# Node update of a four-layer graph network: W4 and its activations as float16 halves, b3 as a column

## The chip, the cores and the metric

The kernel runs on one core of one Trainium2 chip. The metric is the time of an execution in microseconds, the median of three runs.

## The reference

Four graph layers run one after the other on 10000 nodes with 512 features and 2500 edges. The change is in the third layer. In it, `agg` is the sum of the edges' messages at each node:

```python
def mish(x):
    return x * jnp.tanh(jax.nn.softplus(x))
u = mish(jnp.concatenate([x, agg], axis=-1) @ W3 + b3)
out = u @ W4 + b4
y = x + out
mu = jnp.mean(y, axis=-1, keepdims=True)
var = jnp.mean(jnp.square(y - mu), axis=-1, keepdims=True)
return (y - mu) * jax.lax.rsqrt(var + LN_EPS) * gamma + beta
```

Ahead of it, `x` is the layer-normalised and rectified state; its result is added to the unnormalised state. The sum is normalised and rectified again for the fourth layer.

## The kernel before

**Data.** Nodes are kept in 79 tiles of 128, in a slot order in which the 20 last tiles (the zone) hold all nodes that receive edges. The input of a layer lies in SBUF for all tiles at once (`slots`), turned (features on partitions), as two float16 halves: a high half and the remainder. A float32 product with such an operand is made of three float16 products (high x high, low x high, high x low), for which the weights are split in halves too.

**`prepare`** (lines 226 to 703) does this for the weights listed in `units` (line 133). It loads them into `slots`, VectorE reduces each to its largest magnitude (L590), a power of two per matrix is derived (`up`, its inverse `down`), and then ScalarE makes the high half (L439) and VectorE the low half (L629) in jobs of up to 2048 columns per partition; SP stores them. At the end of SP's queue stands the store of the edge selections. b4 and b3 are cut into three bfloat16 parts there (L646 to L652). W4 isn't among the units and stays float32.

**`edge_messages`** (L1799) goes over the 20 zone tiles. Its `totals` (L1877) writes the messages' share of the first product, scaled, to `zagg_d`.

**`node_update`** (L1962) works on pairs of tiles; a step of each engine's program handles stages of several pairs, and each engine executes its own queue in order. `of_pair(v, lag, stage, which)` issues a stage for the pair `lag` steps back, `whole_pair` for both tiles at once. `by_pairs` (L1935) writes 6 steps out, loops over the next 22 and writes the rest out. In step P:

- TensorE: `update`(P), the first product, in four chunks of 128 features by 256 nodes: a product of b3's three parts with ones (L2217) and 12 float16 products (L2221) each; then `second`(P-1, tile 0), `turn`(P-2, both tiles; L222) and `second`(P-1, tile 1). `second` starts with b4 (L2230), adds the layer's own input through a scaled identity (L2234, 8 products), waits for all of times_z of the pair and makes four float32 products of 512 columns with W4 (L2239); each stands in the trace as two passes.
- ScalarE: `next_rows` (L743, the rectified normalisation) of both tiles of P-2, then Sigmoid(P), Ln(P), `hi`(P-2; L2195), Tanh(P). Sigmoid, Ln and Tanh (L2167) work on halves of the pair's activations, 512 columns, and each of the three is preceded by a table load. mish(z) is z times -tanh(ln(sigmoid(-z))) with the signs folded in.
- VectorE: `residual`(P-2, tile 1), `add_messages`(P) (zone only), `y_stats`(P-1, tile 0), `residual`(P-1, tile 0), `lo`(P-2; L2140), `times_z`(P) (L2110, two of 512 columns), `y_stats`(P-1, tile 1). `y_stats` (L716 on `u_ps_o`, L2121) and `residual` (L2126, L2132, L716 on `u_x`) give the layer's result and the moments of the next normalisation.
- GpSimd: the factors of both normalisations from these moments, `u_n_sh` (L738) last, and beta added to the state (L2055).

`next_rows` waits for `u_n_sh`, `turn` for `next_rows`, `hi` and `lo` for `turn`. `uT`, the activations, has two buffers (one per pair), the PSUM tiles `ps_z` and `ps_o` two each.

Of the kernel before, what the change touches and what calls it, by code (L numbers as in the profile page):

```python
# [5 lines left out]
P = 128  # L6
F32 = mybir.dt.float32
F16 = mybir.dt.float16
# [8 lines left out]
C = D // P  # L17
# [29 lines left out]
SIGMOID_FLOOR = 2.0 ** -80  # L47
PEEL = 12
# [60 lines left out]
def gnn_program(nc, x, src, dst, edge_attr, Wc, bc, Wlin, blin, Wself, Wneigh, bsage, W1, b1, W2, b2,  # L109
# [20 lines left out]
    bias_d = dram("bias_parts", [3, 2 * D], BF16)  # L130


    units = {"conv": (Wc, 1), "edge": (W1[0:2 * D, :], 2), "update": (W3[0:D, :], 1),
# [43 lines left out]
    bn_cols = sb(top, "bn_cols", [P, 3 * C])  # L177
# [50 lines left out]
    def prepare():  # L228
        with ExitStack() as ctx:
# [24 lines left out]
            assert jrow_at + P <= (NT - 1) * D  # L254
            VEC = 2 * D // 16
# [15 lines left out]
            bn_rows = sb(ctx, "g_bn_rows", [3 * C, P])  # L271
# [44 lines left out]
            def _(sp):  # L316
# [3 lines left out]
                for k, v in enumerate((b4, b3)):  # L320
                    sp.dma_start(vec[k * D // 16:(k + 1) * D // 16, :], v.rearrange("(p a) -> p a", a=16)).then_inc(
                        s_vec, 16)
                for k, v in enumerate((bl, gamma3, beta3)):
                    sp.dma_start(bn_rows[k * C:(k + 1) * C, :], v.rearrange("(c p) -> c p", p=P)).then_inc(s_bn, 16)
# [133 lines left out]
            def _(dve):  # L458
# [155 lines left out]
                dve.wait_ge(s_exp, 3)  # L614
                nc.vector.tensor_scalar(out=inv[:, :], in0=ex[:, :], scalar1=-1.0, scalar2=254.0,
# [24 lines left out]
                for k in range(ET // 2, len(jobs)):  # L640
                    low_half(k)

                dve.wait_ge(s_vec, 32)
                u_no = unit_no["update"]
                last_half = slice(D // 16, VEC)
                link(nc.vector.tensor_scalar(out=vec[last_half, :], in0=vec[last_half, :],  # L646
                                             scalar1=up[last_half, u_no:u_no + 1], scalar2=SCALE_LN, op0=MUL, op1=MUL))
# [17 lines left out]
                nc.vector.tensor_copy(bn_cols[:, :], ps_line[:, P:P + 3 * C])  # L665

            @block.tensor
            def _(pe):
# [32 lines left out]
                pe.wait_ge(s_bn, 48)  # L701
                nc.tensor.transpose(ps_line[:, P:P + 3 * C], bn_rows[:, :], ident[0:3 * C, 0:3 * C]).then_inc(s_bnT, 1)
# [1096 lines left out]
    def edge_messages():  # L1799
        with ExitStack() as ctx:  # L1800
# [12 lines left out]
            s_w, s_f, s_mm, s_r, s_sum, s_aT, s_mm3, s_tot = sems("n", "w f mm r sum aT mm3 tot")  # L1813
# [41 lines left out]
            def _(dve):  # L1855
# [21 lines left out]
                def totals(v):  # L1877
                    b = v.buf(2)
                    dve.wait_ge(s_mm3, v.t + 1)
                    wait_count(dve, t_out[b], 16 * v.uses(2))  # L1880
                    nc.vector.tensor_scalar(out=tot[b][:, :], in0=ps_g[b][:, :], scalar1=scale[:, 0:1],
                                            scalar2=None, op0=MUL).then_inc(s_tot, 1)
                pipeline(dve, ET, (0, z_sum), (0, cap), (0, lambda v: mish.poly(dve, v)), (1, add), (3, totals),
                         (0, lambda v: mish.result(dve, r[:, :], v)), peel=8)
# [77 lines left out]
    def node_update():  # L1962
        with ExitStack() as ctx:
            w3 = sb(ctx, "u_w3", [P, 2 * cols["update"]], F16)
            w4 = sb(ctx, "u_w4", [P, C * D])
            gam, bet = (sb(ctx, f"u_{n}", [P, D]) for n in ("gam", "bet"))
            b3_rows = sb(ctx, "u_b3_rows", [3, D], BF16)
            b4_rows = sb(ctx, "u_b4_rows", [3, D], BF16)
            ones3 = sb(ctx, "u_ones3", [3, 2 * P], BF16)
            f = sb(ctx, "u_f", [P, 1])  # L1970
            minus_f = sb(ctx, "u_minus_f", [P, 1])
            unscale = sb(ctx, "u_unscale", [P, P], F16)
            uT = [sb(ctx, f"u_uT{b}", [P, C * 2 * P]) for b in range(2)]
# [6 lines left out]
            (s_w, s_f, s_w4, s_ones, s_mm, s_added, s_s, s_l, s_th, s_u, s_mm4, s_yn, s_xb, s_ry, s_x3, s_h4,  # L1980
             s_turn, s_hi, s_lo) = sems(
                "u", "w f w4 ones mm added s l th u mm4 yn xb ry x3 h4 turn hi lo")
# [21 lines left out]
            def _(sp):  # L2004
                sp.dma_start(w3[:, :], split_d["update"][:, :]).then_inc(s_w, 16)
                sp.dma_start(b3_rows[:, :], bias_d[:, D:2 * D]).then_inc(s_w, 16)
                sp.dma_start(b4_rows[:, :], bias_d[:, 0:D]).then_inc(s_w, 16)
                sp.dma_start(w4[:, :].rearrange("p (c n) -> p c n", c=C),
                             W4.rearrange("(c p) n -> p c n", p=P)).then_inc(s_w, 16)
# [38 lines left out]
            def _(pool):  # L2048
                nc.gpsimd.memset(ones3[:, :], 1.0).then_inc(s_ones, 1)
                pool.wait_ge(s_w, 96)  # L2050
# [105 lines left out]
            def _(act):  # L2156
# [348 lines left out]
```

## Time and profile before

| | |
|---|---|
| Runs | 3074.42, 3079.21, 3087.73 us; median 3079.21 |
| Profiled execution | 3073.27 us, its span 3071.0 us |
| Mean granted TensorE clock | 0.95 of full |
| Busy, TensorE | 2573.3 us, 84% of the span |
| Busy, VectorE | 1851.7 us, 60% |
| Busy, ScalarE | 1505.4 us, 49% |
| Busy, GpSimd | 1221.5 us, 40% |
| Node update | first product at 1990.84 us, stage ends at about 2640 us |

In the rows below, PE is TensorE's matmul, DVE is VectorE, ACT is ScalarE, POOL is GpSimd. L12 is line 12 of the kernel. A group's row gives the instructions of one line and form: count, busy us in all, mean ns of one, then the engine's idle time just before them and what ended it. A timeline row gives the start in us from the span's start and the time that a run of equal instructions covers; idle time before it stands in brackets. The ends of matmuls are modelled, so their spacing is to be read from start to start.

### The profile page before, as it was taken

The numbers are of one execution on the slowest core, as the hardware profiler recorded it, in microseconds if no ns is written. First come the engines' busy times: TensorE is split into PE (matmuls) and PEld (weight loads), VectorE is DVE, ScalarE is ACT, GpSimd is POOL, SyncE is SP. The second block draws the span as 40 slices with busy tenths as digits, with TensorE's granted clock in tenths as the row PEclk, the third lists the DMA queues.
The fourth block names the chain that finished last, engine by engine and source line by source line (L and its number), as shares of the span: only waits on it lengthen the run. The fifth ranks groups of instructions, "written<-read, shape, count | busy, mean of one in ns | idle before, by whom it ended". The sixth has DMA issues, their size and how long they took to land. (4 is left out here: it accounts for less than half of the span.)

```text
span 3071.0 us, 44367 instructions
## 1 busy us (share of the span) xinstructions
PE 2573.3 (84%) x13170; PEld 1453.0 (47%) x13170; DVE 1851.7 (60%) x4344; ACT 1505.4 (49%) x2128; POOL 1221.5 (40%) x2065
## 2 busy tenths in 40 slices
PE   0347888789887999798979969799999999899964
PEld 0234554344443445344544547565555555444443
DVE  8744876578666876799864435345555566423333
ACT  7235665345333533355335756466666666332270
POOL 3666874236332332365545511133333333100146
PEclk9999998899998999899989989899999999999976
DMA  5154442278766887666553322322222234101268
GB/s 173 59 213 124 150 145 92 78 184 201 134 123 156 203 171 152 192 221 220 181 182 105 101 80 85 103 81 95 96 99 102 89 134 138 71 1 38 57 225 312
DMA packets 379160, 412.03 MB, mean 134 GB/s; under 512 B 198351, under 2 KB 237683, under 8 KB 376316
## 3 DMA queue, kind: packets, MB, share of 16 engines
q1 hardware_dynamic: 350364, 335.34, 37.0%
q0 software_dynamic: 28640, 74.78, 8.1%
q8 instruction: 78, 1.28, 0.2%
q14 instruction: 78, 0.64, 0.1%
HBM read 171.50 MB, written 197.28 MB: 120 GB/s over the span
## 5 line engine op out<-in xcount | busy, mean ns | idle before, releaser
L215 PE MATMUL s_ps_z<-s_w,slots 128*128 128x512 f16 x2844 | 645.7, 384 | 41.7 <-DMA s_bias<-in_L_gnn_b 41.7
L215 PEld LDWEIGHTS s_ps_z<-s_w,slots 128*128 128x128 f16 (+1 forms) x2844 | 280.9, 99 | 363.3 <-DMA s_bias<-in_L_gnn_b 43.1
L1571 ACT ACTIVATE s_g<-s_g,s_rn 128x512 f32<-128x512 f32 x237 | 170.0, 717 | 287.7 <-POOL s_rn L1461 287.7
L2239 PE MATMUL u_ps_o<-u_w,u_uT 128*128 128x512 f32 x632 | 288.6, 599 | 0.2 <-DVE u_uT L2110 0.2
L1461 POOL TENSOR_TENSOR s_rn<-s_em,minus_half 128x1 f32<-128x1 f32 x237 | 179.6, 758 | 253.0 <-DVE s_em L1515 245.1
L1500 DVE SCALAR_TENSOR_TENSOR s_g<-s_ps_z,s_f,s_bias 128x512 f32<-128x512 f32 x237 | 177.9, 751 | 140.3 <-PE s_ps_z L215 132.0
L2221 PE MATMUL u_ps_z<-slots,u_w 128*128 (+2 forms) x1920 | 236.7, 273 | 0.0
L2349 PE MATMUL z_ps_z<-slots,z_w 128*128 128x512 f16 (+1 forms) x960 | 211.7, 380 | 7.2 <-DMA z_w<-split_root 7.2
L2221 PEld LDWEIGHTS u_ps_z<-slots,u_w 128*128 128x128 f16 x1920 | 173.9, 98 | 37.7 <-issue 0.4
L716 DVE BATCH_NORM_STATS2 u_ny_st<-u_ps_o 128x6 f32<-128x512 f32 x79 | 54.7, 692 | 213.7 <-PE u_ps_o L2239 213.7
L743 ACT ACTIVATE u_h<-u_x,u_n_sh,u_n_rs 128x512 f32<-128x512 f32 x79 | 64.3, 814 | 229.3 <-POOL u_n_sh L738 229.3
L2239 PEld LDWEIGHTS u_ps_o<-u_w,u_uT 128*128 128x128 f32 x632 | 113.9, 190 | 113.7 <-issue 113.3
L1508 DVE SCALAR_TENSOR_TENSOR s_junk<-s_g 128x512 f32<-128x512 f32 x237 | 164.5, 694 | 4.1
L2167 ACT ACT_TABLE_LOAD x120 | 154.0, 1283 | 26.3 <-PE u_ps_z L2221 24.1
L215 PE MATMUL s_ps_z<-s_wn,s_aT 128*128 128x512 f16 x720 | 165.2, 379 | 0.0
L2318 DVE BATCH_NORM_STATS2 z_stats<-slots 128x6 f32<-128x512 f32 (+1 forms) x76 | 52.2, 687 | 185.7 <-ACT slots L2335 185.7
L743 ACT ACTIVATE s_h<-s_x,s_norm_sh,s_norm_rs 128x512 f32<-128x512 f32 x79 | 64.2, 813 | 176.0 <-POOL s_norm_sh L738 95.9
L2349 PEld LDWEIGHTS z_ps_z<-slots,z_w 128*128 128x128 f16 x960 | 94.6, 99 | 116.0 <-DMA z_w<-split_root 7.6
L2335 ACT ACTIVATE slots<-z_ps_z,bn_cols,z_f 128x512 f32<-128x512 f32 (+1 forms) x76 | 58.7, 772 | 158.3 <-PE z_ps_z L2349 158.2
L1292 POOL DMA_INDIRECT z_m<-h_rows,src_s x20 | 19.0, 950 | 257.1 <-DVE z_aT L1338 251.7
L215 PEld LDWEIGHTS s_ps_z<-s_wn,s_aT 128*128 128x128 f16 x720 | 70.4, 98 | 85.0
L1526 DVE SCALAR_TENSOR_TENSOR s_halves<-s_g,s_halves 128x512 f16<-128x512 f32 x158 | 108.0, 684 | 2.5 <-ACT s_halves L1559 2.5
(370 smaller groups left out, 5445.0 us busy)
## 6 DMA issues: line engine op xcount, KB each, us to landing
h_rows<-s_g SPq DMA_DIRECT2D x158, 256.0 KB
x_rows<-q_x SPq DMA_DIRECT2D x79, 256.0 KB
s_x<-x_rows SPq DMA_DIRECT2D x79, 256.0 KB
x_rows<-s_x SPq DMA_DIRECT2D x79, 256.0 KB
h_rows<-s_h SPq DMA_DIRECT2D x79, 256.0 KB
u_x<-x_rows SPq DMA_DIRECT2D x79, 256.0 KB
x_rows<-u_x SPq DMA_DIRECT2D x79, 256.0 KB
h_rows<-u_h SPq DMA_DIRECT2D x79, 256.0 KB
```

Of the source, the lines that this page charges most:

```text
L215: ins = nc.tensor.matmul(out_ap, a(c), w[:, part * size + c * n:part * size + (c + 1) * n], start=first and c == 0 and m == 0, stop=stop a ...
L743: return nc.scalar.activation(out_ap, in_ap, func, scale=self.rstd[b][:, 0:1], bias=self.shift[b][:, 0:1])
L1461: nc.gpsimd.tensor_tensor(out=rn[b][:, :], in0=em[b][:, :], in1=minus_half[:, :], op=POW).then_inc(s_rn, 1)
L1500: nc.vector.scalar_tensor_tensor(out=g[b][:, :], in0=ps_z[v.buf(4)][:, :], scalar=f[:, 0:1], in1=bias[:, :], op0=MUL, op1=ADD).then_inc(s_ ...
L1508: nc.vector.scalar_tensor_tensor(out=junk[:, :], in0=r[:, :], scalar=0.0, in1=r[:, :], op0=MAX, op1=MUL, accum_out=en[e][:, 0:1]).then_inc ...
L1526: nc.vector.scalar_tensor_tensor(out=part[:, D:2 * D], in0=g[v.buf(ng)][:, :], scalar=scale_out, in1=part[:, 0:D], op0=MUL, op1=SUB).then_ ...
L1571: nc.scalar.activation(g[b][:, :], g[b][:, :], ACT.Relu, scale=rn[v.buf(2)][:, 0:1]).then_inc(s_h, 1)
L2167: nc.scalar.activation(part, z if first else part, func, scale=scale, **kw).then_inc(sem, 1)
L2221: ins = nc.tensor.matmul(z, w3[:, at:at + P], pair_slots[:, :, part * D + k * P:part * D + (k + 1) * P], start=False, stop=k == C - 1 and ...
L2239: ins = nc.tensor.matmul(ps_o[b][:, :], ut_tile(v, c), w4[:, c * D:(c + 1) * D], start=False, stop=c == C - 1)
L2335: nc.scalar.activation(z_of(zx, g, c)[:, 0:n], ps_z[c][:, 0:n], ACT.Identity, scale=f[:, 0:1], bias=bn_cols[:, c:c + 1]).then_inc(s_z, 1)
L2349: ins = nc.tensor.matmul(out_ap, weights[:, at:at + P], a(k), start=first and k == 0 and m == 0, stop=stop and k == C - 1 and m == 2)
```

## The change

W4 becomes a unit of `prepare` and is split in float16 halves. The activations `u` are split too: after times_z, ScalarE writes `u_hi` (u times a scale g, as float16) and VectorE `u_lo` (the remainder); the second product is then 12 float16 products of 512 columns for each tile. The scale g is a power of two found on the chip from the largest message share (a maximum of each zone tile, taken in `edge_messages`) and b3. b3 is no longer multiplied on TensorE: it stands as a column per chunk of 128 features, as Sigmoid's bias on ScalarE and as the scalar of times_z on VectorE, so both go by chunks of 256 columns, four a pair. A table set that holds both Sigmoid and Tanh is loaded ahead of Tanh, so that Sigmoid needs no load of its own. `uT` has one buffer, as have `u_hi` and `u_lo`. The loop of VectorE in `edge_messages` is written out in full.

```diff
-    units = {"conv": (Wc, 1), "edge": (W1[0:2 * D, :], 2), "update": (W3[0:D, :], 1),
+    units = {"conv": (Wc, 1), "edge": (W1[0:2 * D, :], 2), "update": (W3[0:D, :], 1), "out": (W4, 1),
...
+    def load_sigmoid_and_tanh(act):
+        act.add_instruction(mybir.InstLoadActFuncSet(name=nc.get_next_instruction_name(), act_func_set_id=SIGMOID_AND_TANH,
+                                                     engine=mybir.EngineType.Activation))
...
                     nc.vector.tensor_scalar(out=tot[b][:, :], in0=ps_g[b][:, :], scalar1=scale[:, 0:1],
                                             scalar2=None, op0=MUL).then_inc(s_tot, 1)
+                    dve.wait_ge(s_tot, v.t + 1)
+                    nc.vector.tensor_reduce(out=z_max[:, v.t:v.t + 1], in_=tot[b][:, :], op=MAX, axis=AX.X,
+                                            apply_absolute_value=True).then_inc(s_zmax, 1)
...
-            uT = [sb(ctx, f"u_uT{b}", [P, C * 2 * P]) for b in range(2)]
+            uT = sb(ctx, "u_uT", [P, C * 2 * P])
+            u_hi = sb(ctx, "u_hi", [P, C * 2 * P], F16)
+            u_lo = sb(ctx, "u_lo", [P, C * 2 * P], F16)
...
-                def times_z(k):
+                def times_z(v, tiles):
+                    for c in range(C):
+                        dve.wait_ge(s_th, mish_count(v, c // 2))
+                        part = chunk(uT, c, tiles)
+                        ins = nc.vector.scalar_tensor_tensor(out=part, in0=z_chunk(v, c, tiles), scalar=b3_cols[:, c:c + 1],
+                                                             in1=part, op0=ADD, op1=MUL)
+                        if c % 2:
+                            ins.then_inc(s_u, 1)
+
+                def lo_u(k):
                     def stage(v, tiles):
-                        b = v.j // 2
-                        dve.wait_ge(s_th, mish_count(v, k))
...
+                        dve.wait_ge(s_uhi, mish_count(v, k))
+                        nc.vector.scalar_tensor_tensor(out=half(u_lo, k, tiles), in0=half(uT, k, tiles), scalar=g[:, 0:1],
+                                                       in1=half(u_hi, k, tiles), op0=MUL, op1=SUB).then_inc(s_ulo, 1)
...
-                    whole_pair(v, 0, times_z(0))
-                    whole_pair(v, 0, times_z(1))
+                    whole_pair(v, 0, times_z)
+                    whole_pair(v, 0, lo_u(0))
+                    whole_pair(v, 0, lo_u(1))
                     of_pair(v, 1, y_stats, (1,))
...
+                def sigmoid(v, tiles):
+                    for c in range(C):
+                        z_there(v, c // 2)
+                        if c % 2 == 0:
+                            wait_count(act, s_ulo, mish_count(v, c // 2) - 2)
+                        ins = nc.scalar.activation(chunk(uT, c, tiles), z_chunk(v, c, tiles), ACT.Sigmoid,
+                                                   scale=minus_f[:, 0:1], bias=minus_b3[:, c:c + 1])
+                        if c % 2:
+                            ins.then_inc(s_s, 1)
...
+                def tanh(v, tiles):
+                    load_sigmoid_and_tanh(act)
+                    for k in range(2):
+                        act.wait_ge(s_l, mish_count(v, k))
+                        nc.scalar.activation(half(uT, k, tiles), half(uT, k, tiles), ACT.Tanh, scale=-1.0).then_inc(s_th, 1)
+
+                def hi_u(v, tiles):
+                    wait_count(act, s_mm4, v.t)
+                    for k in range(2):
+                        act.wait_ge(s_u, mish_count(v, k))
+                        nc.scalar.activation(half(u_hi, k, tiles), half(uT, k, tiles), ACT.Copy,
+                                             scale=g[:, 0:1]).then_inc(s_uhi, 1)
...
                     whole_pair(v, 0, tanh)
+                    whole_pair(v, 0, hi_u)
...
-                    pe.wait_ge(s_u, 2 * v.g + 2)
+                    pe.wait_ge(s_uhi, 2 * v.g + 2)
+                    for part in range(2):
+                        for c in range(C):
+                            nc.tensor.matmul(ps_o[b][:, :], chunk_of_tile(u_hi, v, c),
+                                             w4[:, part * cols["out"] + c * D:part * cols["out"] + (c + 1) * D],
+                                             start=False, stop=False)
+                    pe.wait_ge(s_ulo, 2 * v.g + 2)
                     for c in range(C):
-                        ins = nc.tensor.matmul(ps_o[b][:, :], ut_tile(v, c), w4[:, c * D:(c + 1) * D],
+                        ins = nc.tensor.matmul(ps_o[b][:, :], chunk_of_tile(u_lo, v, c), w4[:, c * D:(c + 1) * D],
                                                start=False, stop=c == C - 1)
```

Left out of it here: the calculation of g and of the scaled b3 and b4 columns on VectorE at the start of the stage (some 20 one-column operations and one product of 128 columns on TensorE), b3's own load in `prepare`, and the smaller edits that go with them.

## Rows read from the trace of the kernel before

**Rows 1.** Windows, node update: busy us per engine, granted clock (PEclk), DMA

```profile
2067.00:2427.00 360.00, 360.00 (x2105) 213.52 (x2103) 196.11 (x443) 227.92 (x291) 136.69 (x314) 1.00 0.28 99
```

**Rows 2.** Timeline, TensorE, one pair: start us, us, engine, line, tiles, count

```profile
2215.12 3.65 PE L2239 MATMUL u_ps_o<-u_w,u_uT 128*128 128x512 f32 x8
...
2218.61 1.04 PE L222 MATMUL u_ps_t<-ident,u_h 128*128 128x128 f32 x8
...
2223.94 0.28 PE L2217 MATMUL u_ps_z<-u_ones,u_b_rows 3*128 3x256 bf16 x1
...
2224.15 1.48 PE L2221 MATMUL u_ps_z<-slots,u_w 128*128 x12
```

**Rows 3.** Timeline, ScalarE, one pair

```profile
2213.93 0.81 ACT L743 ACTIVATE u_h<-u_x,u_n_sh,u_n_rs 128x512 f32<-128x512 f32 x1 [5.11 <-POOL u_n_sh L738]
...
2214.76 1.28 ACT L2167 ACT_TABLE_LOAD   x1
...
2216.06 1.26 ACT L2167 ACTIVATE u_uT<-u_ps_z,u_minus_f 128x512 f32<-128x512 f32 x2
...
2217.34 1.28 ACT L2167 ACT_TABLE_LOAD   x1
...
2218.64 1.33 ACT L2167 ACTIVATE u_uT<-u_uT,floor_col 128x512 f32<-128x512 f32 x2
...
2219.88 1.06 ACT L2195 ACTIVATE slots<-u_ps_t 128x512 f32 x2
...
2220.96 1.28 ACT L2167 ACT_TABLE_LOAD   x1
...
2222.25 1.15 ACT L2167 ACTIVATE u_uT<-u_uT 128x512 f32<-128x512 f32 x2
...
2230.01 0.81 ACT L743 ACTIVATE u_h<-u_x,u_n_sh,u_n_rs 128x512 f32<-128x512 f32 x1 [5.16 <-POOL u_n_sh L738]
```

**Rows 4.** Timeline, VectorE, one pair

```profile
2222.67 1.29 DVE L2140 SCALAR_TENSOR_TENSOR slots<-u_ps_t,slots 128x512 f32 x2
...
2223.87 1.28 DVE L2110 TENSOR_TENSOR u_uT<-u_ps_z,u_uT 128x512 f32<-128x512 f32 x2
...
2225.07 0.69 DVE L716 BATCH_NORM_STATS2 u_ny_st<-u_ps_o 128x6 f32<-128x512 f32 x1
```

**Rows 5.** Timeline, TensorE, float16 products of the last layer

```profile
2689.83 15.49 PE L2349 MATMUL z_ps_z<-slots,z_w 128*128 128x512 f16 x71
```

**Rows 6.** ScalarE by form: count, busy us, mean ns, idle before, releaser

```profile
L2167 ACT ACT_TABLE_LOAD x120 | 154.0, 1283 | 26.3 <-PE u_ps_z L2221 24.1
...
L2167 ACT ACTIVATE u_uT<-u_ps_z,u_minus_f 128x512 f32<-128x512 f32 x78 | 49.4, 683 | 1.7 <-PE u_ps_z L2221 1.2
...
L2335 ACT ACTIVATE slots<-z_ps_z,bn_cols,z_f 128x512 f32<-128x512 f32 x72 | 56.0, 778 | 145.0 <-PE z_ps_z L2349 144.9
...
L1571 ACT ACTIVATE s_g<-s_g,s_rn 128x512 f32<-128x512 f32 x237 | 170.0, 717 | 287.7 <-POOL s_rn L1461 287.7
...
L2167 ACT ACTIVATE u_uT<-u_ps_z,u_minus_f 128x256 f32<-128x256 f32 x2 | 0.8, 470 | 0.0
```

**Rows 7.** VectorE by form, pointer scalar

```profile
L2132 DVE SCALAR_TENSOR_TENSOR u_x<-u_ps_o,u_ny_rs,u_x 128x512 f32<-128x512 f32 x79 | 59.3, 751 | 16.8 <-POOL u_ny_rs L2065 16.5
...
L1254 DVE SCALAR_TENSOR_TENSOR s_m<-s_carry_w,s_carry_on,s_ps_a 128x128 f32<-128x128 f32 x240 | 67.4, 343 | 57.2 <-PE s_ps_a L1316 47.0 <-issue 7.7
```

**Rows 8.** VectorE by form, preparation

```profile
L590 DVE TENSOR_REDUCE w_mx<-slots 128x1 f32<-128x2048 f32 x9 | 19.8, 2279 | 0.0
...
L629 DVE SCALAR_TENSOR_TENSOR w_parts<-slots,up,w_parts 128x2048 f16<-128x2048 f32 x11 | 25.8, 2351 | 3.7 <-ACT w_parts L439 3.7
```

**Rows 9.** Windows, edge messages

```profile
1900.00:1950.00 50.00, 50.00 (x303) 37.56 (x302) 28.38 (x64) 31.55 (x37) 7.61 (x6) 1.00 0.28 86
```

**Rows 10.** Windows, two stretches where TensorE waited in pieces

```profile
280.00:288.00 8.00, 5.44 (x23) 3.08 (x23) 3.45 (x10) 2.86 (x5) 6.68 (x12) 1.00 0.44 128
...
443.00:460.00 17.00, 14.18 (x61) 8.51 (x60) 11.61 (x33) 9.73 (x17) 13.63 (x26) 0.90 0.45 140
```

More of the change, by code:

```diff
@@ L614, in _ @@
                 dve.wait_ge(s_exp, 3)
+                two = slice(unit_no["update"], unit_no["out"] + 1)
+                link(nc.vector.tensor_scalar(out=ex[:, two], in0=ex[:, two], scalar1=157.0, scalar2=None, op0=MIN))
                 nc.vector.tensor_scalar(out=inv[:, :], in0=ex[:, :], scalar1=-1.0, scalar2=254.0,
@@ L641, in _ @@
                     low_half(k)
[L643 to L647, printed above, removed]
+                dve.wait_ge(s_vec, 16)
                 for m in range(3):
@@ L1985, in node_update, with chunk_of_tile, half, chunk @@
             normy, norm3 = Norm(ctx, "u_ny", 2), Norm(ctx, "u_n3", 2)
-            u_no = unit_no["update"]
+            u_no, o_no = unit_no["update"], unit_no["out"]
             block = ctx.enter_context(nc.Block())
-            def ut_tile(v, c):
-                return uT[v.j // 2][:, c * 2 * P + (v.j % 2) * P:c * 2 * P + (v.j % 2 + 1) * P]
+            def chunk_of_tile(buf, v, c):
+                return buf[:, c * 2 * P + (v.j % 2) * P:c * 2 * P + (v.j % 2 + 1) * P]
+            def half(buf, k, tiles):
+                return buf[:, k * D:(k + 1) * D].rearrange("p (c n) -> p c n", c=2)[:, :, 0:tiles * P]
+            def chunk(buf, c, tiles):
+                return buf[:, c * 2 * P:c * 2 * P + tiles * P]
+            def z_chunk(v, c, tiles):
+                return ps_z[v.j // 2][c // 2][:, (c % 2) * 2 * P:(c % 2) * 2 * P + tiles * P]
             def mish_count(v, k):
@@ L2156, in _ @@
             def _(act):
-                act.wait_ge(s_f, 2)
-                def each_half(sem, before, func, scale, bias=None, first=False):
-                    def stage(v, tiles):
-                        b = v.j // 2
-                        for k in range(2):
-                            before(v, k)
-                            part = uT[b][:, k * D:(k + 1) * D].rearrange("p (c n) -> p c n", c=2)[:, :, 0:tiles * P]
-                            z = ps_z[b][k][:, :].rearrange("p (c n) -> p c n", c=2)[:, :, 0:tiles * P]
-                            kw = {} if bias is None else {"bias": bias}
-                            nc.scalar.activation(part, z if first else part, func, scale=scale, **kw).then_inc(sem, 1)
-                    return stage
+                act.wait_ge(s_f, 1)
@@ L2182, in _ @@
-                sigmoid = each_half(s_s, z_there, ACT.Sigmoid, minus_f[:, 0:1], first=True)
-                log = each_half(s_l, s_there, ACT.Ln, 1.0, bias=floor_col[:, 0:1])
-                tanh = each_half(s_th, l_there, ACT.Tanh, -1.0)
+                def sigmoid(v, tiles):
[7 more added lines that the diff above has]
+                            ins.then_inc(s_s, 1)
@@ new lines, in log @@
+                def log(v, tiles):
+                    for k in range(2):
+                        act.wait_ge(s_s, mish_count(v, k))
+                        nc.scalar.activation(half(uT, k, tiles), half(uT, k, tiles), ACT.Ln, scale=1.0,
+                                             bias=floor_col[:, 0:1]).then_inc(s_l, 1)
+                def tanh(v, tiles):
[3 more added lines that the diff above has]
+                        nc.scalar.activation(half(uT, k, tiles), half(uT, k, tiles), ACT.Tanh, scale=-1.0).then_inc(s_th, 1)
@@ L2215, in update @@
                     for c in range(C):
-                        z = ps_z[b][c // 2][:, (c % 2) * 2 * P:(c % 2) * 2 * P + tiles * P]
-                        nc.tensor.matmul(z, b3_rows[:, c * P:(c + 1) * P], ones3[:, 0:tiles * P], start=True, stop=False)
+                        z = z_chunk(v, c, tiles)
                         for k in range(C):
```

130 lines of the change are left out of this document (79 added, 51 removed).

## The prediction

> **What bounds the kernel now.** I read four views, from coarse to fine. The windows of the node update (the stage that the change touches) come first [rows 1]: over 360 us TensorE is busy for 360.00 of 360.00 at the full granted clock, ScalarE for 63% and VectorE for 54%. Read alone, this says that whatever is taken from TensorE comes off the time. The timeline of one pair of tiles gives the period: ScalarE's L743 for the pair's second tile starts at 2213.93 and again at 2230.01 [rows 3], 16.08 us. TensorE fills it without a gap [rows 2].
>
> The third look is the one that matters: is there a second chain of nearly the same length? ScalarE's idle time before L743 ends at GpSimd's `u_n_sh` [rows 3], so ScalarE waits there, and its queue is in order: the next pair's Sigmoid stands behind that L743. Follow it round. NR (L743 of the pair P-2, tile 1), table load, Sigmoid(P), load, Ln(P), `hi` (P-2), load, Tanh(P) [rows 3]; times_z(P) on VectorE, then y_stats of (P-1, tile 1) [rows 4], then its residual, its moments and GpSimd's factors, then NR of (P-1, tile 1): the same instruction one pair later. This is a closed loop of one period. From 2213.93 to the end of Tanh at 2223.40 is 9.47 us. times_z could start 0.04 after the first half of Tanh, at 2222.90; it started at 2223.87, because VectorE still had `lo` [rows 4], which goes back to TensorE's output of (P-1, tile 0). So 0.97 us of the 16.08 is slack, and the loop by itself is 15.11 us. From y_stats (2225.07) to the next NR (2230.01) it takes 4.94 us [rows 3, 4].
>
> TensorE's bound is thus 16.1 and the loop's 15.1. At most 1 us a pair can be had from TensorE alone, some 37 us over the 37 periods between the first and the last pair.
>
> **The change, TensorE.** The second product is 8 float32 passes in 3.49 us (2215.12 to 2218.61) [rows 2]; 12 passes in float16 at 0.216 us each ((15.49 - 0.39) / 70) [rows 5] take 2.59 us: 0.90 off per tile, 1.80 per pair. The b3 products go: 0.21 us each (2223.94 to 2224.15) [rows 2], four a pair, 0.84. TensorE's own period becomes 16.08 - 2.64 = 13.44 us.
>
> **The change, the loop.** Rows on ScalarE overlap a little: two Sigmoids of 683 ns [rows 6] cover 1.26 us, so one starts 0.10 before the other ends.
> - Sigmoid's table load goes. NR to Sigmoid was 2.13 us (2213.93 to 2216.06) [rows 3]; without it, NR's 0.81 less the overlap, 0.71. That is **-1.42**.
> - Sigmoid in four chunks of 256 with a pointer bias. A 256-column one with a pointer scale alone takes 470 ns; pointer scale and bias against pointer scale alone is 778 against 683 ns on 512 columns [rows 6], 0.095 more. So 0.565 each, 0.47 apart: 1.98 against 1.26 to 1.27, **+0.71**. Lower end 1.58 if the second pointer were free.
> - Ln, `hi` and Tanh with their two loads are as before. Tanh still ends 0.5 us after its first half, so the loop passes through the end of its second half.
> - times_z becomes four scalar_tensor_tensor with a pointer: 343 ns on 128 columns, 751 on 512 [rows 7], so 0.48 on 256, 0.39 apart. Started 0.04 after Tanh's first half, the fourth ends 1.16 after Tanh's end.
> - New on ScalarE, `hi_u`: the second waits for that fourth chunk (0.04) and takes 0.72 (717 ns for a scaled copy of 512 columns) [rows 6]: 1.92 after Tanh's end.
> - New on VectorE, `lo_u`: its second waits for that (0.04), and y_stats can follow 0.66 later (751 less the same overlap) [rows 7]: 2.62 after Tanh's end, against 0.70 in the old loop. Together **+1.92**.
> - y_stats of (P-1, tile 1) stays behind all this in VectorE's queue, so the residual, the factors and NR wait for it; the 4.94 stay.
>
> Loop: 15.11 - 1.42 + 0.71 + 1.92 = 16.32 us, above TensorE's 13.44 and 0.24 above the present 16.08. The bound passes from TensorE to the loop, and TensorE idles some 2.8 us a pair, before the transpose of the tile whose NR is late. Over 37 periods: **+9 us**. The float16 halves spend on ScalarE and VectorE, in series, what the loop has to spare.
>
> The other new waits cost nothing: `hi_u` waits for the second product of the pair before, which ends some 4 us earlier (NR + 0.9, transposes, 3.4 us of product, against NR + 9.2); Sigmoid's wait for `lo_u` of the pair before ends 5 us ahead; VectorE's `lo` and the residual of tile 0 are done about 1.4 us before times_z. TensorE reaches `hi_u` and `lo_u` after 5.7 us of the next pair's products. Message additions run in the idle time before NR.
>
> **The ends of the stage.** Fill and drain pass the longer chain once each, the drain with TensorE's own saving against it: +1 each, **+2**. The scale's calculation is some 20 one-column operations, each below 343 ns [rows 7], at most 7 us; its result is needed first by the second product, which stands behind two pairs of first products, so I take nothing, and up to 3 us as the upper end.
>
> **Preparation.** One more matrix of 2048 columns per partition: VectorE reads it for the maximum, 2.28 us, and makes its low half, 2.35 us [rows 8]; both stand in VectorE's serial chain, at whose end the big store of the selections is issued. The b3 scaling there goes. **+4**; from 2 (the store still draining) to 8 (the copies in and out too, which I hold to be hidden).
>
> **Edge messages.** A 512-column maximum per tile on VectorE (about 0.7 us). TensorE is busy for 50.00 of 50.00 us there [rows 9], which hides it: 0, upper end 1 if the last is exposed. Unrolling this loop: 0.
>
> **Sum.** 9 + 2 + 4 = +15 us. The profiled execution is 3073.27 us by its own time (span 3071.0, 2.3 around it) and becomes 3088; it is 6 us below the median of the runs, so against the median of 3079.2 it is **3094 us**, +0.5%. A measurement of this kernel can tell about 0.5% (15 us) from no change, so this stands at that edge.
>
> **A rule against the row, on the load.** The row prices a load at 1.283 us [rows 6] with 0.02 us around it [rows 3]. The Trainium skill ("ScalarE: Activation LUTs", section "What ACT_TABLE_LOAD costs") adds a drain of 1.38 us to each switch, 2.66 in all. By it the loop would lose about 1.3 us more. No drain is to be seen between NR's end (2214.74) and the load (2214.76), so the sum goes by the row.
>
> **Rivals.**
> 1. *Slower: the clock.* TensorE, now with a wait in each pair, is granted the lower clock after it, and work at 1.2 GHz takes twice as long. Where TensorE waited in pieces the granted clock was 0.90 of full over one stretch of 17 us, but 1.00 over another with 2.6 us of idle in 8 [rows 10], so it happens, not always. The place is the work behind the wait. It decides from 2.8 us lost per pair, 5.6 us at half speed; below that the loop hides it. At 6.8 us of half speed the period is 13.5 + 3.4 = 16.9: 0.6 x 37 = 22 more, 3116 us. Against it: a shorter wait follows from each slow stretch, which undoes its cause. The Trainium skill ("TensorE: Matmul & The Clock Gate", section "HAM oscillation — how this bites in real kernels") describes kernels that go back to the slow clock at each wait; by that rule this would be the likely case, by rows 10 half of it.
> 2. *Faster: the removed load gives back more than its record*, as much again, 1.28 us: period 15.0, -39 + 6 us, 3046. For: nothing in the rows; the page named above says so.
> 3. *Faster: TensorE stays the bound*, because the loop I drew has a gap that I don't see: 13.5 us, -98 + 6, 2988. Against: ScalarE's idle time of 5.1 us ends at `u_n_sh` in every pair [rows 3].
> 4. *The load doesn't go*: a third load stays in each pair: 16.32 + 1.42, +61 + 6, 3146. The 120 loads of before are three a pair [rows 6]; after, some 81 are due.
>
> **Numbers.** My forecast 0.69; its own range: Sigmoid's bias free (-0.4 a pair) to 0.05 us more at each of eight hand-overs (+0.4), 3079 to 3109. It crosses the 0.5% line: of it 0.03 faster, 0.41 same, 0.25 slower. Rival 1 0.14, rival 2 0.08, rival 3 0.06, rival 4 0.03. Faster 0.17, same 0.41, slower 0.42. The range of 3062 to 3118 takes in the forecast's own and rival 1, and leaves out rivals 2, 3 and 4, 0.17.
>
> **What would show it.** Right: NR to NR at 16.3 us; TensorE idle 2 to 3 us a pair with ScalarE's NR as releaser; 81 table loads; about 0.7 us less between NR and Ln, 1.9 more between Tanh and y_stats; preparation 4 us longer. Wrong: a period below 15.9 or TensorE without idle time; y_stats starting before `lo_u`; a granted clock well below 1 in the stage; a drain that was hidden before.

## The result and the profile after

The changed kernel takes 3098.4 us (median of six runs, 3090.1 to 3101.9), the kernel before 3076.8 in the six runs on the same chip (3072.7 to 3087.7): a ratio of 1.0064, interval 1.0043 to 1.0084. It is slower by 0.6%, just past what a measurement can tell. The profiled execution took 3097.62 us, its span is 3095.9.

The page's first part, to be read against the table of before (busy us, share of the span, instructions; the mean granted clock is 0.94 of full):

```profile
PE 2505.1 (81%) x13328; PEld 1443.3 (47%) x13328; DVE 1947.1 (63%) x4543; ACT 1533.7 (50%) x2250; POOL 1219.7 (39%) x2065
```

TensorE has 68 us less to do and the span is 25 us longer. Three views show why. The windows of the node update, to be read against [rows 1] (busy us of TensorE, its weight load, VectorE, ScalarE, GpSimd; granted clock), and what TensorE waited for in them (us in all, times, the longest):

```profile
2067.00:2427.00 360.00, 316.45 (x2157) 204.42 (x2155) 237.85 (x528) 237.70 (x354) 132.82 (x309) 0.92 0.28 96
```

```profile
PE u_ps_t L228 <- ACT u_h L746: 43.4, 19, 3.2
```

TensorE was busy for all of these 360 us before and now has 43.6 us of idle time. Nearly all of it, 43.4 us in 19 waits (22 pairs pass in the window), stands before the transposes of the tile whose rectified normalisation (NR, now L746) comes late. The granted clock (the last figure but two of the row) fell from 1.00 to 0.92 of full.

The timeline of ScalarE over one pair, against [rows 3]:

```profile
2227.91 0.81 ACT L746 ACTIVATE u_h<-u_x,u_n_sh,u_n_rs 128x512 f32<-128x512 f32 x1 [5.09 <-POOL u_n_sh L741]
2228.63 1.91 ACT L2234 ACTIVATE u_uT<-u_ps_z,u_minus_b,u_minus_f 128x256 f32<-128x256 f32 x4
2230.56 1.28 ACT L2242 ACT_TABLE_LOAD   x1
2231.86 1.33 ACT L2242 ACTIVATE u_uT<-u_uT,floor_col 128x512 f32<-128x512 f32 x2
2233.10 1.06 ACT L2267 ACTIVATE slots<-u_ps_t 128x512 f32 x2
2234.18 1.28 ACT L223 ACT_TABLE_LOAD   x1
2235.47 1.15 ACT L2249 ACTIVATE u_uT<-u_uT 128x512 f32<-128x512 f32 x2
2237.11 1.45 ACT L2255 ACTIVATE u_hi<-u_uT,u_g 128x512 f16<-128x512 f32 x2 [0.48 <-DVE u_uT L2165]
...
2244.20 0.81 ACT L746 ACTIVATE u_h<-u_x,u_n_sh,u_n_rs 128x512 f32<-128x512 f32 x1 [4.94 <-POOL u_n_sh L741]
```

NR to NR is 2244.20 - 2227.91 = 16.29 us; it was 16.08. ScalarE still waits for GpSimd's `u_n_sh` for 5 us in each pair. Between NR and Ln one load is gone; behind Tanh stands `hi_u` (L2255). VectorE over the same pair, against [rows 4]:

```profile
2223.55 0.18 DVE L2185 BATCH_NORM_AGGREGATE u_ny_mv<-u_ny_st 128x2 f32<-128x6 f32 x1
...
2224.07 0.76 DVE L2190 SCALAR_TENSOR_TENSOR u_ps_o<-u_ps_o,u_ny_mv,u_gam 128x512 f32<-128x512 f32 x1 [0.35 <-DVE u_ny_mv L2185]
...
2236.13 1.66 DVE L2165 SCALAR_TENSOR_TENSOR u_uT<-u_ps_z,u_b_cols,u_uT 128x256 f32<-128x256 f32 x4 [0.92 <-ACT u_uT L2249]
2237.86 1.47 DVE L2173 SCALAR_TENSOR_TENSOR u_lo<-u_uT,u_g,u_hi 128x512 f16<-128x512 f32 x2
2239.25 0.69 DVE L719 BATCH_NORM_STATS2 u_ny_st<-u_ps_o 128x6 f32<-128x512 f32 x1
```

From the end of Tanh (2235.47 + 1.15 = 2236.62) to y_stats (L719) at 2239.25 it is 2.63 us. Before it was 1.67 (2223.40 to 2225.07), of which 0.97 was slack behind `lo`, so 0.70 in the loop itself. times_z (L2165) is no longer held up by `lo`: it waits for Tanh. TensorE, against [rows 2]:

```profile
2228.78 1.11 PE L228 MATMUL u_ps_t<-ident,u_h 128*128 128x128 f32 x4 [3.18 <-ACT u_h L746]
...
2231.19 3.62 PE L2313 MATMUL u_ps_o<-u_w,u_hi 128*128 128x512 f16 x8
2234.60 1.13 PE L2318 MATMUL u_ps_o<-u_w,u_lo 128*128 128x512 f16 x4
2235.57 5.40 PE L2294 MATMUL u_ps_z<-slots,u_w 128*128 x48
2240.90 0.38 PE L2304 MATMUL u_ps_o<-u_b_rows,u_ones 3*128 3x512 bf16 x1
...
2241.68 1.89 PE L2313 MATMUL u_ps_o<-u_w,u_hi 128*128 128x512 f16 x8
```

The eight high products (L2313) cover 3.62 us for one tile and 1.89 for the other: the first ones ran at the lower clock, 1.2 GHz (0.50 granted from 2227.98 to 2234.80), after the wait of 3.18 us. The operations by form, against [rows 6] and [rows 7] (count, busy us, mean ns of one, idle before):

```profile
L2234 ACT ACTIVATE u_uT<-u_ps_z,u_minus_b,u_minus_f 128x256 f32<-128x256 f32 x156 | 74.7, 555 | 0.4 <-PE u_ps_z L2294 0.3
...
L2255 ACT ACTIVATE u_hi<-u_uT,u_g 128x512 f16<-128x512 f32 x78 | 56.3, 722 | 18.9 <-DVE u_uT L2165 18.8
...
L2242 ACT ACT_TABLE_LOAD x40 | 51.3, 1283 | 0.7
L223 ACT ACT_TABLE_LOAD x40 | 51.3, 1283 | 0.7
```

```profile
L2165 DVE SCALAR_TENSOR_TENSOR u_uT<-u_ps_z,u_b_cols,u_uT 128x256 f32<-128x256 f32 x156 | 64.7, 477 | 48.1 <-ACT u_uT L2249 48.1
...
L2173 DVE SCALAR_TENSOR_TENSOR u_lo<-u_uT,u_g,u_hi 128x512 f16<-128x512 f32 x78 | 57.5, 752 | 2.6
```

There are 81 loads in this stage, 40 for Ln, 40 ahead of Tanh, one at its start. The preparation's end shows in GpSimd's first gather, in the kernel before, in the one changed, and in run r6 below, in this order (timeline, GpSimd):

```profile
198.42 1.01 POOL L921 DMA_INDIRECT slots<-in_x,node_i  x1 [0.36 <-issue]
```

```profile
204.86 1.01 POOL L924 DMA_INDIRECT slots<-in_x,node_i  x1 [0.36 <-issue]
```

```profile
200.87 1.01 POOL L921 DMA_INDIRECT slots<-in_x,node_i  x1 [0.35 <-issue]
```

Where the time went in the two profiled executions, each stage from its first to its last product (us):

| | before | after | difference |
|---|---|---|---|
| first product of layer 1 (what stands ahead of it is the preparation) | 200.7 | 207.7 | +7.0 |
| layers 1 and 2 | 411.8, 981.0 | 414.6, 984.5 | +2.8, +3.5 |
| edge messages, both parts | 171.6, 172.5 | 168.9, 172.3 | -2.7, -0.1 |
| node update | 645.8 | 656.6 | +10.8 |
| layer 4, output layer | 292.5, 110.6 | 294.5, 113.4 | +2.0, +2.8 |
| between the stages and at the end | | | -1.2 |
| whole span | 3071.0 | 3095.9 | +24.8 |

Preparation and node update give 17.8. The layers that the change does not touch differ between executions too: over the eleven traces here layer 1 runs from 410.7 to 416.9 us, layer 2 from 980.7 to 985.0, the output layer from 108.6 to 113.4. Layer 4 takes 293.7 to 296.5 in the seven traces with the changed preparation and 291.9 to 294.0 in the four with the old code, so some 2 us there may belong to the change; no run looked for the reason. The medians differ by 21.6.

### The profile page after: what moved, and what is told of

Read it like the earlier page. It is cut to its first block and busy times, and to the rows that moved or that the text cites. A ratio compares the mean times of both kernels' runs of the same rounds, so it can differ in the third digit from the quotient of the medians.

```text
span 3095.9 us, 45160 instructions
## 1 busy us (share of the span) xinstructions
PE 2505.1 (81%) x13328; PEld 1443.3 (47%) x13328; DVE 1947.1 (63%) x4543; ACT 1533.7 (50%) x2250; POOL 1219.7 (39%) x2065
## 5 line engine op out<-in xcount | busy, mean ns | idle before, releaser
L2294 PE MATMUL u_ps_z<-slots,u_w 128*128 (+2 forms) x1920 | 215.8, 273 | 0.0
L2294 PEld LDWEIGHTS u_ps_z<-slots,u_w 128*128 128x128 f16 x1920 | 187.2, 99 | 30.5
L2313 PE MATMUL u_ps_o<-u_w,u_hi 128*128 128x512 f16 x632 | 180.0, 436 | 7.2 <-ACT u_hi L2255 7.2
L746 ACT ACTIVATE u_h<-u_x,u_n_sh,u_n_rs 128x512 f32<-128x512 f32 x79 | 63.7, 806 | 197.0 <-POOL u_n_sh L741 197.0
L746 ACT ACTIVATE s_h<-s_x,s_norm_sh,s_norm_rs 128x512 f32<-128x512 f32 x79 | 64.2, 813 | 176.0 <-POOL s_norm_sh L741 94.7
L228 PE MATMUL u_ps_t<-ident,u_h 128*128 128x128 f32 x316 | 53.6, 296 | 78.3 <-ACT u_h L746 78.1
L2196 DVE SCALAR_TENSOR_TENSOR u_x<-u_ps_o,u_ny_rs,u_x 128x512 f32<-128x512 f32 x79 | 59.3, 751 | 91.5 <-POOL u_ny_rs L2085 91.2
L2081 POOL TENSOR_TENSOR u_ny_ve<-u_ny_mv,u_eps_y 128x1 f32<-128x1 f32 x79 | 15.1, 191 | 243.1 <-DVE u_ny_mv L2185 243.1
```

The lines of the kernel that those rows point to most:

```text
L746: return nc.scalar.activation(out_ap, in_ap, func, scale=self.rstd[b][:, 0:1], bias=self.shift[b][:, 0:1])
L2196: nc.vector.scalar_tensor_tensor(out=x2[b][:, :], in0=ps_o[v.buf(2)][:, :], scalar=normy.rstd[v.buf(2)][:, 0:1], in1=x2[b][:, :], op0=MUL, ...
L2294: ins = nc.tensor.matmul(z, w3[:, at:at + P], pair_slots[:, :, part * D + k * P:part * D + (k + 1) * P], start=k == 0 and m == 0, stop=k = ...
L2313: nc.tensor.matmul(ps_o[b][:, :], chunk_of_tile(u_hi, v, c), w4[:, part * cols["out"] + c * D:part * cols["out"] + (c + 1) * D], start=Fal ...
```

## The experiments

Each ran beside the kernel before on the same chip, and a ratio is against those runs. "Period" is NR to NR in the trace, for a pair outside the hardware loop where nothing else is said.

### A third load, and two loads in the kernel before

r3 puts Sigmoid's own load back into the changed kernel:

```diff
-                    load_sigmoid_and_tanh(act)
```

> The changed kernel without the explicit load of the common set: Tanh and Sigmoid each get a load of their own again, three a pair. Theory: the loop grows by the row's 1.28 us and the overlap that is lost, 1.42 us a pair: 37 x 1.42 = 53 us, 3151 us, period 17.7. Rival (a load costs 2.66 us, as the Trainium skill, ScalarE: Activation LUTs, section What ACT_TABLE_LOAD costs, has it): 98 us, 3196. Rival (TensorE with its slow clock is the bound): less than 15 us.

Measured: 3148.5 us, ratio 1.0239 (1.0218 to 1.0260); period 17.70, +1.41. ScalarE's timeline:

```profile
2224.82 0.81 ACT L746 ACTIVATE u_h<-u_x,u_n_sh,u_n_rs 128x512 f32<-128x512 f32 x1 [4.93 <-POOL u_n_sh L741]
2225.65 1.28 ACT L2234 ACT_TABLE_LOAD   x1
2226.95 1.93 ACT L2234 ACTIVATE u_uT<-u_ps_z,u_minus_b,u_minus_f 128x256 f32<-128x256 f32 x4
```

NR to Sigmoid is 2.13 us, in the changed kernel 0.72. A load costs this loop 1.41 us: its record of 1.28, 0.02 us on either side, and the 0.1 us by which two neighbours would have overlapped. A further drain of 1.38 us for each switch, as the Trainium skill has it ("ScalarE: Activation LUTs", section "What ACT_TABLE_LOAD costs"), would by an estimate from its figure have given a period near 19; the measurement decides against it here.

r4 does the reverse, the joint table set in the kernel before (two loads a pair, nothing else changed):

```diff
+    def load_sigmoid_and_tanh(act):
...
+                    if v.j in (0, 2) and (not isinstance(v.t, int) or v.t < NT):
+                        load_sigmoid_and_tanh(act)
```

> The kernel before with the common set loaded ahead of Tanh, so two loads a pair instead of three, nothing else. Theory (TensorE bounds it): nothing, 3077 within 6 us, the period stays 16.1 and ScalarE waits 1.4 us longer ahead of NR. Rival (the loop through ScalarE is the bound already before): 37 x 1.42 = 53 us less, 3024.

Measured: 3080.2 us, ratio 1.0006 (0.9994 to 1.0018), period 16.10. The freed time shows as waits of ScalarE, though not all where it was expected: over the 360 us of [rows 1] it waits 143.6 us ahead of NR (133.5 before) and 18.7 us ahead of `hi` (none before). The same load is worth 1.41 us where the loop is the bound, and nothing where TensorE is.

### Is it the place of y_stats in VectorE's queue?

r1 takes the changed kernel and puts y_stats and the residual of tile 1 ahead of `lo` and times_z:

```diff
-                    of_pair(v, 2, residual, (1,))
...
+                    of_pair(v, 1, y_stats, (1,))
+                    of_pair(v, 1, residual, (1,))
                     of_pair(v, 2, lo)
...
-                    of_pair(v, 1, y_stats, (1,))
```

> The changed kernel with one edit: on VectorE, y_stats and residual of tile 1 of the pair P-1 stand ahead of lo and times_z(P), no longer behind lo_u(P). Theory (the loop over ScalarE, VectorE and GpSimd is the bound, and it is closed by y_stats standing behind lo_u): the loop is cut, TensorE becomes the bound at 13.5 us a pair, 37 x 2.8 = 103 us less than the changed kernel: about 2995 us, TensorE without idle time in the stage. Rival (the slow clock after TensorE's waits is the bound, the waits having another cause): the period stays above 16, within 10 us of 3098. A rival of my own doubt: another chain comes next, at 14 to 15 us a pair: 3015 to 3050.

Measured: 3031.4 us, ratio 0.9844 (0.9826 to 0.9862), so the changed kernel gets some 67 us faster by an order alone. The period is 14.29 (in the loop 14.46 and 14.57 in turn): not the 13.5 of the theory, but the doubt, a next chain at 14 to 15 us. TensorE's and ScalarE's timelines show the next chain:

```profile
2218.37 0.62 PE L2307 MATMUL u_ps_o<-u_unscale,slots 128*128 128x128 bf16 x8
2220.36 1.90 PE L2313 MATMUL u_ps_o<-u_w,u_hi 128*128 128x512 f16 x8 [1.37 <-ACT u_hi L2255]
```

```profile
2213.87 1.15 ACT L2249 ACTIVATE u_uT<-u_uT 128x512 f32<-128x512 f32 x2
2218.86 1.45 ACT L2255 ACTIVATE u_hi<-u_uT,u_g 128x512 f16<-128x512 f32 x2 [3.83 <-DVE u_uT L2165]
```

ScalarE now waits 3.83 us for times_z, and TensorE 1.37 us for `hi_u` before the second product. The chain is second product, y_stats, residual, `lo`, times_z, `hi_u`, second product: VectorE's queue again, with another member last. That this is the chain is read from these waits; r5 tests it.

r2 makes the same move in the kernel before.

> The same reordering in the kernel before. Theory (TensorE is the bound at 16.1 us there, the loop has 1 us of slack): nothing, 3077 within 6 us, the period 16.1. Rival (the loop was the bound already): the loop is cut here too, the time falls by 30 us or more.

Measured: 3086.5 us, ratio 1.0039 (1.0026 to 1.0051); the period stays at 16.1. That is 7.1 us above its neighbours' median, where at most 6 had been expected. The node update takes 654.8 us against 645.8; at its end TensorE waits 4.66 us in one place and 1.46 in another for times_z, which now stands behind the moved y_stats and residual (0.2 us in all before). The order is worth nothing, even a little less, where TensorE is the bound.

r5 takes r1 and moves `lo` behind `lo_u`, off that chain:

```diff
-                    of_pair(v, 2, lo)
                     whole_pair(v, 0, times_z)
                     whole_pair(v, 0, lo_u(0))
                     whole_pair(v, 0, lo_u(1))
+                    of_pair(v, 2, lo)
```

> The reordered changed kernel (y_stats and residual of tile 1 ahead of times_z), and lo of the pair P-2 moved behind lo_u(P). Theory: in the reordered kernel the next chain is TensorE's second product, then y_stats, residual, lo, times_z, hi_u and the next second product, 14.3 us; lo stands in it with 1.2 us, so it becomes 13.1 and TensorE with 13.44 the bound: 37 x 0.85 = 31 us less than the reordered kernel, about 3000 us, TensorE without idle time. Rival (what holds the period at 14.3 to 14.5 is not this chain): within 8 us of 3031.

Measured: 3015.9 us, ratio 0.9782 (0.9761 to 0.9803), 16 us more than expected; period 13.84 where TensorE's 13.44 had been expected, and 14.67 in the last pairs, which add messages. The timelines of TensorE, VectorE and GpSimd show why:

```profile
2227.12 1.04 PE L2318 MATMUL u_ps_o<-u_w,u_lo 128*128 128x512 f16 x4 [0.50 <-DVE u_lo L2173]
```

```profile
2222.24 1.66 DVE L2165 SCALAR_TENSOR_TENSOR u_uT<-u_ps_z,u_b_cols,u_uT 128x256 f32<-128x256 f32 x4
2223.97 3.09 DVE L2173 SCALAR_TENSOR_TENSOR u_lo<-u_uT,u_g,u_hi 128x512 f16<-128x512 f32 x2
2226.98 1.28 DVE L2204 SCALAR_TENSOR_TENSOR slots<-u_ps_t,slots 128x512 f32 x2
```

```profile
2223.56 2.95 POOL L2075 TENSOR_TENSOR u_x<-u_x,u_bet 128x512 f32<-128x512 f32 x2
```

TensorE waits for `u_lo`. Two `lo_u` cover 3.09 us here and 1.47 in the changed kernel; beside them run GpSimd's two additions of beta, 2.95 us here and 2.49 where they run alone. r1 shows the same to a lesser degree (VectorE, then GpSimd):

```profile
2217.90 1.65 DVE L2165 SCALAR_TENSOR_TENSOR u_uT<-u_ps_z,u_b_cols,u_uT 128x256 f32<-128x256 f32 x4
2219.61 1.99 DVE L2173 SCALAR_TENSOR_TENSOR u_lo<-u_uT,u_g,u_hi 128x512 f16<-128x512 f32 x2
```

```profile
2217.89 2.49 POOL L2075 TENSOR_TENSOR u_x<-u_x,u_bet 128x512 f32<-128x512 f32 x2
```

times_z (L2165) runs wholly beside the additions there and isn't longer for it; of the two `lo_u`, which cover 1.99 us, the first starts while the second addition still runs. r9 tests whether the two slow each other. It is r5 with one wait more, so that the additions come after `lo_u`:

```diff
                     pool.wait_ge(x_in[b], 16 * (v.uses(4) + 1))
+                    pool.wait_ge(s_ulo, mish_count(v, 1))
```

> Edit: the kernel with `lo` last, and GpSimd's two additions of beta wait until VectorE has written `u_lo` of the same pair (VectorE's residual of that pair comes one pair later). Question: in the kernel with `lo` last two `lo_u` cover 3.09 us where they cover 1.47 in the changed kernel, and the two additions on GpSimd cover 2.95 us where one takes 1.27. Theory A: the two engines slow each other when `lo_u` and the addition run together. Then `lo_u` is back at 1.5 us for two, `u_lo` is there 1.6 us sooner, TensorE's wait of 0.50 us ahead of the low products goes, and the period falls from 13.84 to about 13.45 (12 float16 products and the rest of TensorE's work): 3000 us (2993 to 3008). Theory B: `lo_u` is long there for a reason of its own (what it waits for, or the tiles it reads), and stays at 3 us: 3016, period 13.84. Doubt: the additions now run 2225.5 to 2228, beside `lo`, which may be slowed in its turn; then `lo` is seen longer than 1.28 for two, and y_stats behind it is late.

Measured: 2984.6 us, ratio 0.9697 (0.9674 to 0.9720), 31 us below r5 and below the 2993 to 3008 expected; period 13.09 (in the loop 13.15 and 13.27 in turn). The timelines of VectorE and GpSimd, the windows of one pair, and `lo_u` by form in r5 and in r9:

```profile
2208.97 1.48 DVE L2174 SCALAR_TENSOR_TENSOR u_lo<-u_uT,u_g,u_hi 128x512 f16<-128x512 f32 x2
2210.36 1.28 DVE L2205 SCALAR_TENSOR_TENSOR slots<-u_ps_t,slots 128x512 f32 x2
```

```profile
2210.53 2.51 POOL L2076 TENSOR_TENSOR u_x<-u_x,u_bet 128x512 f32<-128x512 f32 x2 [1.92 <-DVE u_lo L2174]
```

```profile
2200.92:2214.07 13.15, 13.15 (x102) 8.88 (x100) 10.79 (x25) 10.68 (x17) 6.11 (x15) 1.00 0.37 124
```

```profile
L2173 DVE SCALAR_TENSOR_TENSOR u_lo<-u_uT,u_g,u_hi 128x512 f16<-128x512 f32 x78 | 119.1, 1564 | 2.6
```

```profile
L2174 DVE SCALAR_TENSOR_TENSOR u_lo<-u_uT,u_g,u_hi 128x512 f16<-128x512 f32 x78 | 57.6, 751 | 2.6
```

`lo_u` is back at 751 ns from 1564 (theory A), and `lo` (1.28) is not slowed by the additions that now run beside it (2.51). TensorE is busy for 13.15 of 13.15 us at the full clock, and for 359.32 of the 360 us from 2067 to 2427, with no wait for another engine: it is the bound at last. This version beats both kernels, the one before by 3.0%.

### Shorter operations in the loop

r8 does Sigmoid and times_z by halves of 512 columns, as before the change, with one bias for both chunks of a half (so b3 of the other chunk is left out). Sigmoid's part of the edit; times_z is changed in the same way:

```diff
-                        ins = nc.scalar.activation(chunk(uT, c, tiles), z_chunk(v, c, tiles), ACT.Sigmoid,
-                                                   scale=minus_f[:, 0:1], bias=minus_b3[:, c:c + 1])
+                        nc.scalar.activation(half(uT, k, tiles), z, ACT.Sigmoid, scale=minus_f[:, 0:1],
+                                             bias=minus_b3[:, 2 * k:2 * k + 1]).then_inc(s_s, 1)
```

> The changed kernel with Sigmoid and times_z by halves of 512 columns instead of chunks of 256; each half uses the b3 column of its first chunk for both, so b3 of the other chunk is left out. Theory: Sigmoid 1.45 instead of 1.98 us (778 ns each, 0.10 overlap), times_z ends 0.92 instead of 1.16 after Tanh: the loop is 0.77 us shorter, 15.5, 28 us less: 3070. Rival (the bound is elsewhere): within 6 us of 3098.

Measured: 3068.9 us, ratio 0.9965 (0.9947 to 0.9983); period 15.60, so the chunks cost 0.69 a pair. ScalarE:

```profile
2214.52 0.81 ACT L746 ACTIVATE u_h<-u_x,u_n_sh,u_n_rs 128x512 f32<-128x512 f32 x1 [5.01 <-POOL u_n_sh L741]
2215.24 1.43 ACT L2233 ACTIVATE u_uT<-u_ps_z,u_minus_b,u_minus_f 128x512 f32<-128x512 f32 x2
...
2230.12 0.81 ACT L746 ACTIVATE u_h<-u_x,u_n_sh,u_n_rs 128x512 f32<-128x512 f32 x1 [4.98 <-POOL u_n_sh L741]
```

Sigmoid covers 1.43 instead of 1.91 (0.48); the other 0.21 is times_z.

### Is TensorE, or its clock, the bound?

r7 gives the changed kernel eight unused products of b4 more per pair, 8 x 0.216 = 1.73 us of TensorE:

```diff
+                    for _ in range(4):
+                        nc.tensor.matmul(ps_o[b][:, :], ones3[:, :], b4_rows[:, :], start=True, stop=True)
```

> The changed kernel with four more b4 products of 512 columns ahead of each second product: 8 x 0.216 = 1.73 us more on TensorE per pair, with no result used. Theory (the loop outside TensorE bounds; TensorE has 2.8 us to spare): nothing, 3098 within 6 us, period 16.3. Rival (TensorE with the slow clock after its waits is the bound): 37 x 1.73 = 64 us more, 3162.

Measured: 3098.2 us, the changed kernel's own time; the period is 16.27. The windows of the stage:

```profile
2067.00:2427.00 360.00, 340.22 (x2337) 212.44 (x2336) 239.14 (x529) 237.50 (x352) 132.42 (x308) 0.97 0.28 96
```

More work on TensorE costs nothing; its waits for NR shrink from 43.4 to 19.8 us in this window, and the granted clock even rises from 0.92 to 0.97.

### The preparation alone

r6 adds only the split of W4 to the kernel before (the halves are read by nobody):

```diff
+    units = {"conv": (Wc, 1), "edge": (W1[0:2 * D, :], 2), "update": (W3[0:D, :], 1), "out": (W4, 1),
```

> The kernel before, with W4 added to the matrices that the preparation splits; its halves are read by nobody. Theory (maximum 2.3 us and low half 2.35 us in VectorE's serial chain): 4 to 6 us more, 3083. Rival (the 20 us that the changed kernel takes more come from the preparation and what it moves in the layers behind it, as its trace with +10 us ahead of the node update could be read): 10 us more or above, 3089.

Measured: 3083.3 us, ratio 1.0012 (0.9998 to 1.0026), +3.0 us by the medians, and the interval does not exclude none. The first gather is 2.45 us later, against 6.44 in the changed kernel (rows of GpSimd above). But the three traces with the old preparation (the kernel before, r2, r4) have it at 198.4, 197.3 and 199.8 us, so 200.9 in r6 is hardly clear of their spread.

## Why the prediction was right or wrong

- **The bound passes from TensorE to the loop: right.** Both halves are shown: more work on TensorE costs nothing (r7), and an order that opens the loop gives 67 us (r1), while the same order gives nothing before the change (r2).
- **The loop's sum: right, 16.32 forecast and 16.29 in the trace.** The three stretches: NR to the end of Tanh 8.76 forecast (9.47 - 1.42 + 0.71) and 8.71 in the trace (2227.91 to 2236.62); from there to y_stats 2.62 and 2.63; y_stats to NR 4.94 and 4.95. The load was forecast at 1.42, and r3 gives 1.41. Sigmoid's +0.71 is +0.65 (1.91 against 1.26); r8 shows that the chunks make up 0.48 of it, beside what they add to times_z.
- **Node update: +11 forecast (9 and 2), +10.8 in the trace, of 8.1 and 2.7: in part by luck.** The first NR of a second tile and the one 37 periods later are 596.0 us apart before (from 2020.03) and 604.1 after (from 2031.86): +8.1, 0.22 a pair. In it are two things that I had not foreseen: the period before is 16.10 outside the loop, not 16.08, and in the 22 steps that run as a loop ten periods were 16.44 instead of 16.29, 1.5 us. Fill and drain, put at 1 each, are +2.0 (29.2 to 31.2 us from the first product to that first NR) and +0.7 (the last period, 13.53 to 14.21).
- **Preparation: mis-sized, inside its range.** "+4; from 2 to 8" against +6.4 at the first gather. W4's unit by itself gives 2.45 there (r6), little more than the spread. The rest isn't a fixed price of the edit. In the changed kernel VectorE waits 4.29 and 1.37 us for TensorE's turned selections at 134.4 and 138.7 us; the longest such wait before is 2.31. In the six traces with the changed preparation in which this wait is 4.3 to 5.6 us, the first gather is at 204.9 to 206.2 us; in r3, with the same preparation but no such wait above 1.6 us, it is at 201.3. What makes the wait long was not tried and stays open.
- **TensorE's own period, "16.08 - 2.64 = 13.44": too long by 0.35.** r9 shows 13.09 with TensorE waiting for no other engine. The term at fault is b3: 0.21 us each, read from the start of its three-row product to the next start [rows 2]. The four chunks with b3 took 6.51 us (start to start, from 2223.94 in the kernel before), the 48 products without it take 2240.90 - 2235.57 = 5.33. So b3 cost 1.18 a pair, not 0.84. The forecast's time did not hang on it; the margin of rival 1, below, did. Rival 3 (TensorE stays the bound, 2988) did not happen; its price is near what r9 reaches, 2984.6.
- **Rival 1, the clock: its condition came true, its price did not, and by little.** In about every second pair TensorE ran at the lower clock; from 2227.98 to 2234.80 the granted clock is 0.50, the 6.8 us that the rival had priced at a period of 16.9. But 0.80 us of it fell into the wait. From its slow transposes at 2228.78 TensorE was busy for 16.09 us, where an undisturbed pair took 13.25 (2294.24 to 2307.49), so it lost 2.84 us, no less than the 2.8 from which the rival was to decide. What it had left is the wait ahead of the next transposes:

```profile
2245.06 0.66 PE L228 MATMUL u_ps_t<-ident,u_h 128*128 128x128 f32 x4 [0.19 <-ACT u_h L746]
```

  In the five pairs from 2067 to 2427 whose stretch begins with such transposes, what is left is 0.27, 0.19 and 0.10 us, and nothing at 2097.87 and 2179.63; even there the transposes start 0.05 us behind NR's end, as everywhere, so the period stayed 16.29 and 16.44. With TensorE's own period at the 13.44 of the forecast it would have had 0.19 us less, and by this estimate some pairs would have been late: that the clock cost nothing is in part luck. r7 shows from the other side that TensorE does not set the time. The Trainium skill ("TensorE: Matmul & The Clock Gate", section "HAM oscillation — how this bites in real kernels") describes a kernel whose clock falls again at each wait. Here it fell behind eight of nine waits of 3 us; the section does not treat a kernel in which the work behind the wait has room, and in these rows the room is what kept the clock from costing time.
- **Rival 2, a load that gives back more than its record: refuted** by the changed kernel's own period (16.29, not 15.0) and by r3 (1.41 for one load). r4's time can't show it, since TensorE is the bound there, but its waits of ScalarE grow by 28.8 us in some 22 pairs, 1.3 a pair. **Rival 4, the load stays: did not happen**, there are 81.
- **The total:** 3094 us forecast and 3098.4 measured; +15 forecast, +21.6 by the medians. Of the 6.6 between them 2.4 are the preparation; the rest is within what the untouched layers differ by between executions, and isn't explained further.

## What to carry to other kernels

When an engine is saturated and a second chain is 6% shorter, price what the change adds to that chain before what it takes from the engine: a split into halves puts its two new operations in series just where the chain passes. Then look at the order in the queue of the engine that the chain crosses. Here three moves in VectorE's and GpSimd's queues, without a single operation less, turned +0.6% into -3.0%, and each became worth making only once the one before had been made. The third could already be read in the rows of r1, in a `lo_u` pair of 1.99 us instead of 1.47.

## What the runs showed of the hardware

- **VectorE and GpSimd slow each other in some pairs of operations.** `lo_u` takes 751 ns alone (r9) and 1564 in the mean beside GpSimd's addition (r5), which goes from 1272 to 1494. times_z (four in 1.65 us, r1) and `lo` (two in 1.28, r9) run beside the same additions unslowed; one of their inputs is in PSUM, while `lo_u` has two in SBUF. The Trainium skill says this ("SBUF — State Buffer", section "🔬 SBUF: two separate sides"): the two engines share a port pair, which a VectorE operation with two SBUF inputs takes as a lock against a GpSimd operation that reads SBUF. These rows agree. It cost 31 us through one place in a queue.
- **Where a hardware loop starts over, time is lost, and how much depends on what stands there.** In the changed kernel VectorE idles 0.35 us between its aggregate at 2223.55 and L2190 at 2224.07, once in two pairs of the loop (0.04 elsewhere), and the period there is 16.44 instead of 16.29: 0.15 us. The kernel before idles 0.23 us at the same place and r8 0.21 to 0.24, and but for the loop's first turn their periods there are at most 0.03 us longer than outside it. In r9 the periods are 13.15 and 13.27 in the loop and 13.09 outside it. That the loop's turn is the cause is read from the place alone; no run wrote the loop out.
- **Behind a wait of 3 us TensorE nearly always ran at the lower clock, but often not at once.** Of nine waits over 3 us between 2067 and 2360 us, eight were followed by high products of one tile that cover 2.9 to 3.6 us instead of 1.89, and in only four of these the transposes right behind the wait were slow too (1.1 us instead of 0.66). Two waits of 1.5 us were followed by slow products as well. None of it moved the period of 16.29 and 16.44 us.
